# Second attention: mask added on VectorE, maximum subtracted on GpSimd, scores freed bank by bank

### What does this kernel compute?

```python
def _L1_xattn_ref(Q, K, V, mask, ...):
    q = _split_heads(Q @ Wq.T + bq)
    k = _split_heads(K @ Wk.T + bk)
    v = _split_heads(V @ Wv.T + bv)
    scores = jnp.einsum('bhqd,bhkd->bhqk', q, k) * NORM
    scores = scores + jnp.where(mask == 0, jnp.float32(-1000000000.0), scores)
    attn = jax.nn.softmax(scores, axis=-1)
    ctx = jnp.einsum('bhqk,bhkd->bhqd', attn, v)
    return ctx.transpose(0, 2, 1, 3).reshape(b, s, D_MODEL) @ Wo.T + bo
```

### Which lines change?

The three mask matmuls of a tile are gone. As soon as one bank of scores is done, VectorE multiplies it by the row's factor, adds the mask and writes the result to SBUF in one operation, which also frees the bank for the next tile; then it takes the maxima of those heads from SBUF. GpSimd subtracts the maxima in place, bank by bank, and in its order of work the root for the next stage now follows the last subtraction. The exponential has no scale any more. A semaphore of an earlier stage was folded into another (not shown).

```diff
@@ -1346,8 +1346,9 @@
                     sem("c_" + n) for n in ("xn_ready", "xT_done", "xT_out", "q_done", "q_out"))
                 q_high = sem("c_q_high")
-                scores_done, max_done, sub_done, exp_done = (
-                    sem("c_" + n) for n in ("scores_done", "max_done", "sub_done", "exp_done"))
+                scores_done, masked, max_done, sub_done, exp_done = (
+                    sem("c_" + n) for n in ("scores_done", "masked", "max_done", "sub_done", "exp_done"))
+                NG = len(HEADS)
                 pT_done, pT_out, o_done, recip_done, on_done = (
                     sem("c_" + n) for n in ("pT_done", "pT_out", "o_done", "recip_done", "on_done"))
@@ -1363,8 +1364,19 @@
                             bias(t)
                         root(pool, folds["c"], 1, REST_C)
-                        with pool.Fori(2, T) as t:
-                            bias(t)
+
+                        def subtract(t):
+                            for g, (h0, h1) in enumerate(HEADS):
+                                pool.wait_ge(max_done, NG * t + g + 1)
+                                s = by_head(sc[:, h0 * NK:h1 * NK])
+                                nc.gpsimd.tensor_tensor(s, s, mx[:, h0:h1].unsqueeze(2).to_broadcast([P, h1 - h0, NK]),
+                                                        ALU.subtract).then_inc(sub_done, 1)
+
+                        subtract(0)
+                        with pool.Fori(1, T - 1) as t:
+                            bias(t + 1)
+                            subtract(t)
+                        subtract(T - 1)
                         root(pool, folds["d"], 0, MOST)
                         for i in (-4, -3):
@@ -1391,23 +1403,19 @@
                         def scores(t):
                             pe.wait_ge(q_low, t + 1)
-                            if later(t):
-                                pe.wait_ge(sub_done, t)
                             b = t // TB
                             for g, (h0, h1) in enumerate(HEADS):
+                                if later(t):
+                                    pe.wait_ge(masked, NG * (t - 1) + g + 1)
                                 first = True
                                 for m in range(DC):
                                     a, z = max(h0, m * HC), min(h1, (m + 1) * HC)
                                     if a < z:
-                                        split_product(nc, bank_cols(ps_s, a, z), [q[:, m, :] for q in qT],
-                                                      [k[:, m, b, (a - m * HC) * NK:(z - m * HC) * NK] for k in KB],
-                                                      first, False, skip_group_check=True)
+                                        mm = split_product(nc, bank_cols(ps_s, a, z), [q[:, m, :] for q in qT],
+                                                           [k[:, m, b, (a - m * HC) * NK:(z - m * HC) * NK] for k in KB],
+                                                           first, z == h1, skip_group_check=True)
                                         first = False
-                                mm = nc.tensor.matmul(by_head(bank_cols(ps_s, h0, h1)), identb[:],
-                                                      bias_c[:, t, :].unsqueeze(1).to_broadcast([P, h1 - h0, NK]),
-                                                      start=False, stop=True, skip_group_check=True)
-                                if g >= 1:
-                                    mm.then_inc(scores_done, 1)
+                                mm.then_inc(scores_done, 1)
 
                         def probs(t, first, last):
@@ -1487,7 +1495,7 @@
                             act.wait_ge(q_out, 2 * t + 2)
                             if later(t):
-                                act.wait_ge(scores_done, 2 * t)
+                                act.wait_ge(scores_done, NG * t)
                             nc.scalar.activation(qT[0][:], q[:], ACT.Copy).then_inc(q_high, 1)
 
@@ -1504,10 +1512,10 @@
 
                         def exps(t):
-                            act.wait_ge(sub_done, t + 1)
+                            act.wait_ge(sub_done, NG * (t + 1))
                             if later(t):
                                 act.wait_ge(pT_done, 3 * t)
-                            nc.scalar.activation(ex[:], sc[:], ACT.Exp, scale=factor[:, bass.ds(t, 1)]).then_inc(exp_done, 1)
+                            nc.scalar.activation(ex[:], sc[:], ACT.Exp).then_inc(exp_done, 1)
 
                         def out_transposes(t):
@@ -1554,7 +1562,7 @@
                             dve.wait_ge(q_high, t + 1)
                             if later(t):
-                                dve.wait_ge(scores_done, 2 * t)
+                                dve.wait_ge(scores_done, NG * t)
                             nc.vector.tensor_tensor(qT[1][:], q[:], qT[0][:], ALU.subtract).then_inc(q_low, 1)
 
@@ -1564,22 +1572,19 @@
                                                     ALU.subtract).then_inc(onT_low, 1)
 
-                        def maxima(t):
-                            dve.wait_ge(scores_done, 2 * t + 1)
-                            nc.vector.tensor_reduce(mx[:, 0:12], ps_s[:, 0:2 * BANK].rearrange("p (g w) -> p g w", g=2)[:, :, 0:6 * NK]
-                                                    .rearrange("p g (h k) -> p g h k", k=NK), AX.X, ALU.max)
-                            dve.wait_ge(scores_done, 2 * t + 2)
-                            nc.vector.tensor_reduce(mx[:, 12:16], by_head(bank_cols(ps_s, 12, 16)), AX.X, ALU.max
-                                                    ).then_inc(max_done, 1)
-
-                        def subtract(t):
-                            dve.wait_ge(max_done, t + 1)
-                            if later(t):
+                        def masked_scores(t, g):
+
+                            h0, h1 = HEADS[g]
+                            s = by_head(sc[:, h0 * NK:h1 * NK])
+                            dve.wait_ge(scores_done, NG * t + g + 1)
+                            if g == 0 and later(t):
                                 dve.wait_ge(exp_done, t)
-                            for n, (h0, h1) in enumerate(HEADS):
-                                op = nc.vector.tensor_tensor(by_head(sc[:, h0 * NK:h1 * NK]), by_head(bank_cols(ps_s, h0, h1)),
-                                                             mx[:, h0:h1].unsqueeze(2).to_broadcast([P, h1 - h0, NK]), ALU.subtract)
-                            op.then_inc(sub_done, 1)
+                            nc.vector.scalar_tensor_tensor(
+                                out=s, in0=by_head(bank_cols(ps_s, h0, h1)), scalar=factor[:, bass.ds(t, 1)],
+                                in1=bias_c[:, t, :].unsqueeze(1).to_broadcast([P, h1 - h0, NK]),
+                                op0=ALU.mult, op1=ALU.add).then_inc(masked, 1)
+                            dve.wait_ge(masked, NG * t + g + 1)
+                            nc.vector.tensor_reduce(mx[:, h0:h1], s, AX.X, ALU.max).then_inc(max_done, 1)
 
                         def norm(t):
@@ -1600,11 +1605,11 @@
                         def step(t):
                             if valid(t):
-                                maxima(t)
+                                masked_scores(t, 0)
+                                masked_scores(t, 1)
+                                masked_scores(t, 2)
                             if valid(t - 2):
                                 low_out(t - 2)
-                            if valid(t):
-                                subtract(t)
                             if valid(t + 1):
                                 low_q(t + 1)
```

More of the change, by code:

```diff
@@ L764, in build @@
             rstd_done = folds["b"][2]
-            ld_b, ld_k, ld_w, ld_c, ld_vb, ones_b, vb_ready, vn_out, stats_b = (
-                sem(n) for n in ("ld_b", "ld_k", "ld_w", "ld_c", "ld_vb", "ones_b", "vb_ready", "vn_out", "b_stats_done"))
+            ld_b, ld_k, ld_w, ld_c, ld_vb, vb_ready, vn_out, stats_b = (
+                sem(n) for n in ("ld_b", "ld_k", "ld_w", "ld_c", "ld_vb", "vb_ready", "vn_out", "b_stats_done"))
             xn_ready, xT_done, xT_out, b_done, bias_in, x_done, hl_out = (
@@ L842, in _ @@
                         nc.gpsimd.memset(rank[:, e:e + 1], float(EXP - e))
-                    nc.gpsimd.memset(sw[:, :, 0:1], 1.0).then_inc(ones_b, 1)
+                    nc.gpsimd.memset(sw[:, :, 0:1], 1.0).then_inc(own_done, 1)
                     root(pool, folds["b"], 1, REST)
-                    pool.wait_ge(own_done, 2)
+                    pool.wait_ge(own_done, 3)
                     for m, w, pat in ((own_k, DH1, []), (own_v, NK, [[P, KC]])):
@@ L849, in _ @@
                                                 pattern=[*pat, [-w, m.shape[-1]]], channel_multiplier=1).then_inc(own_done, 1)
-                    pool.wait_ge(own_done, 4)
+                    pool.wait_ge(own_done, 5)
                     for m, w, pat in ((own_k, DH1, []), (own_v, NK, [[-P, KC]])):
@@ L853, in _ @@
```

(4 more changed lines are left out.)

### What did one profiled run look like?

How to read it: one execution, slowest core, us unless ns; L and a number is a source line. 1 busy time by engine, 2 the same in 40 slices (tenths; PEclk the granted TensorE clock), 3 DMA queues, 4 the chain that set the end, 5 groups by cost and what they waited for, 6 DMA issues and landing times. The chain is left out here.

```text
span 1081.1 us, 21043 instructions
## 1 busy us (share of the span) xinstructions
PE 949.3 (88%) x6438; PEld 861.8 (80%) x6438; DVE 863.2 (80%) x1570; ACT 429.3 (40%) x901; POOL 440.7 (41%) x339
## 2 busy tenths in 40 slices
PE   6869999888999978777799999999968888888897
PEld 4759999876999967656599999999867777777786
DVE  0869888676888858989667777777769999999996
ACT  3413333242333312234255555555544444444442
POOL 1433333532333345674310000101257776667774
PEclk9989999899999989897799999999989999999998
DMA  9220000000000040001000000000000000000000
GB/s 296 80 48 1 0 0 0 1 1 1 1 0 0 0 126 23 0 0 12 1 1 0 0 0 0 0 0 0 2 1 5 15 15 17 17 15 15 15 16 29
DMA packets 30028, 20.30 MB, mean 19 GB/s; under 512 B 15036, under 2 KB 28716, under 8 KB 29996
## 3 DMA queue, kind: packets, MB, share of 16 engines
q1 hardware_dynamic: 29996, 19.89, 6.4%
HBM read 15.37 MB, written 4.19 MB: 18 GB/s over the span
## 5 line engine op out<-in xcount | busy, mean ns | idle before, releaser
L1362 POOL TENSOR_TENSOR X<-X,crow 128x256 f32 (+1 forms) x32 | 23.5, 733 | 206.0 <-DVE xn L193 206.0
L659 POOL TENSOR_TENSOR pn<-ex,rs 128x1232 f32<-128x1232 f32 x32 | 72.1, 2253 | 57.4 <-DVE rs L608 57.4
L121 PE MATMUL d_ps_g<-wgu_high,xqT_high 128*128 128x352 f32 x256 | 87.0, 340 | 8.3 <-DVE xqT_low L1678 8.3
L121 PE MATMUL d_ps_y<-wd_high,hqT_high 128*128 128x256 f32 x192 | 60.6, 316 | 35.0 <-DVE X L1694 34.4
L121 PE MATMUL a_ps_s<-M_high,xnT_high 128*128 (+2 forms) x192 | 82.4, 429 | 7.5 <-DVE sc L596 5.6
L122 PE MATMUL d_ps_g<-wgu_low,xqT_high 128*128 128x352 f32 x256 | 84.2, 329 | 0.0
L123 PE MATMUL d_ps_g<-wgu_high,xqT_low 128*128 128x352 f32 x256 | 84.2, 329 | 0.0
L664 POOL TENSOR_TENSOR X<-X,bo 128x256 f32 (+1 forms) x32 | 23.6, 739 | 148.4 <-DVE xn L193 148.4
L1298 POOL TENSOR_TENSOR q_v<-q_in,q_inv 128x960 f32<-128x960 f32 (+2 forms) x37 | 60.5, 1636 | 51.0 <-DVE q_inv L1291 51.0
L542 PE MATMUL a_ps_y<-VO_high,pT_high 128*128 (+1 forms) x320 | 80.0, 290 | 0.7 <-ACT pT_high L694 0.7
L1722 POOL TENSOR_TENSOR q_in<-sg,su 128x704 f32<-128x704 f32 x32 | 80.3, 2508 | 0.2 <-ACT su L1803 0.2
(11 more groups left out here) (223 smaller groups left out, 2957.0 us busy)
## 6 DMA issues: line engine op xcount, KB each, us to landing
X<-in_x SPq DMA_DIRECT2D x4, 1024.0 KB, 8.9
out<-X SPq DMA_DIRECT2D x32, 128.0 KB, 1.7
wnat<-in_ffn_gu SPq DMA_DIRECT2D x1, 1408.0 KB, 8.3
mask<-in_mask_a SPq DMA_DIRECT2D x4, 308.0 KB, 5.9
mask<-in_mask_c SPq DMA_DIRECT2D x4, 308.0 KB, 6.1
WkT<-in_L_WkT SPq DMA_DIRECT2D x2, 512.0 KB, 5.3
WvT<-in_L_WvT SPq DMA_DIRECT2D x2, 512.0 KB, 7.2
Wq<-in_L_Wq SPq DMA_DIRECT2D x1, 1024.0 KB, 10.2
```

The costliest lines, as they stand in the source:

```text
L121: nc.tensor.matmul(out, lh, rh, start=first, stop=False, **kw)
L659: nc.gpsimd.tensor_tensor(by_head(pn[:]), by_head(ex[:]), rs[:].unsqueeze(2).to_broadcast([P, H, NK]), ALU.mult).then_inc(norm_done, 1)
```

### What were the times without the change?

| what | before |
|---|---|
| time, median of 3 runs (lowest, highest) | 1085.97 us (1085.40, 1088.79) |
| span of the profiled execution | 1081.1 us |
| busy share of the span: TensorE, VectorE, ScalarE, GpSimd | 88%, 80%, 40%, 41% |
| second attention, 640 to 680 us: busy of 40 us, TensorE, VectorE, ScalarE, GpSimd | 40.00, 29.29, 22.22, 3.67 us |
| granted TensorE clock in that stretch, as a share of full | 1.00 |
| one tile there, from the start of its scores to that of the next | 7.75 us (644.10 to 651.85) |
| end of the stage: VectorE's last maxima begin; its shift operation after the root begins | 770.27 us; 775.44 us |
| VectorE, maximum over 960 columns in the last stage, mean of one | 1.14 us |

### What did the forecast say?

TensorE was taken as the second attention's bound, at full clock, 7.75 us a tile. 16 us saved on mask products less 3 us at the stage's end gave 13 us: 1073 us expected, range 1065 to 1085.

### Faster or slower?

Run time went up by 4.6%.

| what | before | after |
|---|---|---|
| time, median of 4 runs each (lowest, highest) | 1085.68 us (1084.32, 1088.79) | 1135.86 us (1132.33, 1139.99) |
| span of the profiled execution | 1081.1 us | 1134.7 us |
| its own time as timed | not recorded | 1136.63 us |
| mean granted TensorE clock over the span | 0.962 | 0.923 |

The ratio is 1.0457, with a 95% interval of 1.0425 to 1.0488: about 50 us slower, where 13 us faster had been forecast.

A forecast was written before the change was run, and what follows sets the result against it.

The forecast's parts named there:

- The mask products on TensorE: Second attention: removing three mask products a tile saves TensorE near 0.5 us a tile, 16 us over 32 tiles.
- about 0.3 us more, near 6 us a tile: Second attention, VectorE: mask operations 0.63, 0.63, 0.47 us; maxima about 0.62, 0.62, 0.47 instead of 1.12 and 0.47.
- So TensorE should stay the bound: Second attention: VectorE near 6 us of a 7.2 us tile, GpSimd about 2.7 us subtraction, so TensorE still bounds.
- The root at the stage's end: 24-tile root on GpSimd, 4.17 us, behind the last subtraction: ends near 778.7 instead of 774.6, shift about 3 us later.
- The way to slower that was feared: Second attention: GpSimd's subtractions stretch mask operations from 1.73 to 3.9 us, VectorE about 8.2 us a tile, near 1103 us; slower 0.10.

### Why was the prediction wrong?

The main cause, in one sentence: VectorE's new order put six operations of mask and maxima ahead of one small subtraction (`low_out`, which forms the low part of the attention output) that TensorE's next product waits for, TensorE stalled for up to 1.3 us in 17 of some 27 steady tiles, and its clock fell to half for part of the time after. With `low_out` moved behind the first of the three banks, and nothing else, the changed kernel took 1083.02 us instead of 1135.86; with the same subtraction moved late in the kernel before, and nothing else, that took 1159.51 us instead of 1085.98.

- **The mask products on TensorE were said to be worth 0.5 us a tile, 16 us: held.** With the stall gone a tile takes 7.18 us instead of 7.75. From tile 2 to tile 31 the changed kernel with `low_out` early and GpSimd's first subtraction ahead of the root needs 208.9 us where the kernel before needs 225.0.
- **VectorE was to get about 0.3 us more, near 6 us a tile: the size held, but its terms did not give it.** The operations as they were priced add up to 1.73 and 1.71 us in place of 1.73 and 1.59, which is 0.12 more. Measured are 1.92 us of mask operations and 1.74 of maxima, 0.34 more, because a mask operation takes 0.69 us and not the 0.63 of the old subtraction. With the stall gone VectorE is busy 33.9 of 40 us at 7.18 us a tile, which is 6.1 us.
- **"So TensorE should stay the bound": this step failed.** The sum of VectorE's work was compared with the length of a tile, and the order in it was not looked at: the wait of TensorE's product of probabilities and values for `low_out` was put at nothing. In the kernel before, `low_out` ended 4.1 us after a tile's scores began at 644.10, 0.7 us before TensorE came to the values product:

```profile
647.76 0.42 DVE L1564 TENSOR_TENSOR c_onT_low<-c_ps_o,c_onT_high 128x256 fp32r<-128x256 f32 x1
648.91 2.32 PE L1433 MATMUL c_ps_o<-VB,c_pT 128*128 x20
```

  After the change it ended at 5.5 us, and TensorE, faster by the mask products, was ready at 4.4. The slack of one operation decided, not the load of the engine, which had over 1 us a tile to spare.
- **The clock was left out.** In the kernel before with `low_out` late, a stall of 0.67 us cost 2.5 us a tile, at a granted clock of 0.83; its first three tiles with that stall, at a clock of 0.98 to 1.00, cost only 0.9 to 1.1. With the stall of the changed kernel filled with useless products, 12 a tile, the clock was 1.00, a tile took 8.70 instead of 9.12 us, and the kernel got about 7 us faster. The Trainium skill, "TensorE: Matmul & The Clock Gate", section "HAM oscillation — how this bites in real kernels", describes this pattern for waits on DMA: each tile's wait throttles the matmuls of the next one. This case's traces agree that it recurs with every steady tile, here with waits on VectorE of 0.67 us, shorter than the waits of that example.
- **The start of the stage was missed.** GpSimd took the reciprocal root for 16 tiles ahead of its first subtraction; it waited 10.00 us for the variance, the root took 2.92, and TensorE waited 5.4 us for the first exponential. With `low_out` early, putting that subtraction ahead of the root as well took the kernel from 1083.02 to 1075.77 us.
- **The root at the stage's end was to delay VectorE's shift by 3 us: the delay came, by another wait, and the price was too small.** In the changed kernel the shift began 10.7 us after the last tile's scores instead of 7.3, so 3.4 us later. But VectorE spent those 3.87 us of idle time waiting for TensorE, whose values product had itself stalled 2.22 us for `low_out` and taken 3.78 us instead of 2.32; the root ended at 827.2, when VectorE had just finished the work behind that wait:

```profile
822.64 3.78 PE L1441 MATMUL c_ps_o<-VB,c_pT 128*128 128x34 f32 x20 [2.22 <-DVE c_onT_low L1572]
826.45 0.26 DVE L1592 RECIPROCAL c_rs<-c_ps_o 128x16 f32<-128x16 f32 x1 [3.87 <-PE c_ps_o L1441]
827.21 0.18 DVE L1264 SCALAR_TENSOR_TENSOR shift<-mean,rstd 128x24 f32<-128x24 f32 x1
```

  With the stalls gone VectorE did wait for the root, 3.94 us, and the end took 6.0 us more than before, as TensorE waited behind the shift too (3.20 us) and ran slower after that wait.
- **The way to slower that was feared, GpSimd's subtractions stretching VectorE's mask operations up to 1103 us: the time did go up, but not by that.** A mask operation took 0.69 us on average, and 0.70 also where it ran from 690.93 to 691.63 while GpSimd was idle from 690.77 to 692.38, so the 0.06 us over the old subtraction is its own.

With the order and the first root mended the time, 1075.77 us, comes near the 1073 that had been forecast for the change as it stood. That is 10.2 us less than the kernel before; the stage's rows give 16.1 in the run of tiles and 0.7 at the start, less 6.0 at the end.

The wait that decided exists because `low_out` reads columns of the PSUM bank that the values product writes. The Trainium skill, "PSUM — Partial Sum Buffer", section "PSUM bank collisions raise a hardware error", says that two engines may not access one bank within a partition at the same time, so software has to order them; no run here shows what happens without the wait.

### What carries over to other kernels?

When work is added to an engine that has time to spare, do not stop at its busy share: list, in its program order, what other engines wait for behind the new work, and compare each result's new time with the time at which it is wanted. Small results that free a buffer for the busiest engine go first. Where TensorE is the bound at full clock, price a stall by more than its length: a short one in every tile cost nearly four times itself here (2.5 us for 0.67), about 1.0 us of it by the stall and 1.5 by the clock.

### What did the runs show of the hardware?

- TensorE's clock fell although its stalls were short: 0.67 us in each tile of 10.27 us went with a granted clock of 0.83, and useless products in place of a stall of up to 1.3 us kept it at 1.00. It did not fall at the first of these stalls: three tiles with 0.67 us each passed at 1.00, 1.00 and 0.98 before it.
- GpSimd's subtraction did stretch one operation of VectorE, the 256-wide one with two SBUF operands (`low_q`): 0.69 us where it fell on the subtractions (in the changed kernel with useless products in the stall), 0.43 in the kernel before. The mask operation, which reads PSUM, kept 0.69 throughout. The Trainium skill, "GPSIMD Engine Reference", section "Key points", says that the two engines share SBUF interfaces and contend when a VectorE instruction has two SBUF inputs; the `low_q` rows agree. It stayed off TensorE's path: in that kernel TensorE did not wait for it.

The rows for that last point, by line from 560 to 800 us in that kernel:

```profile
L1586 DVE SCALAR_TENSOR_TENSOR c_sc<-c_ps_s,factor,bias_c 128x462 f32<-128x462 f32 x54 | 37.5, 694 | 4.7 <-PE c_ps_s L123 4.5 <-issue 0.2
L1570 DVE TENSOR_TENSOR c_qT_low<-c_q,c_qT_high 128x256 fp32r<-128x256 f32 x28 | 19.2, 687 | 1.3 <-ACT c_qT_high L1503 0.8
```
